# Attention and routed FFN on one core: the placement arithmetic of the routing moves from GpSimd to VectorE, and the last sixteen scatters go in two groups

**Profile.** The page is one execution under the profiler, slowest core; times in us unless marked ns, Lnnn a source line. Parts: engine busy times, 40 slices in busy tenths (PEclk is TensorE's granted clock), DMA queues, the critical chain, the costliest instruction groups (busy, mean ns, idle before and its releaser), DMA issues. The chain is left out here.

```text
span 2320.3 us, 49719 instructions
## 1 busy us (share of the span) xinstructions
PE 2174.2 (94%) x18066; PEld 1589.8 (69%) x18066; DVE 1776.5 (77%) x2439; ACT 1355.4 (58%) x1958; POOL 589.9 (25%) x565
## 2 busy tenths in 40 slices
PE   6989997998899799989979998999989999999999
PEld 5655664665566466556646655665679999999998
DVE  7969896896989689688968978889643555556775
ACT  6655664565566456656655665556533555556775
POOL 2160133116013401601240151032240032223222
PEclk9999998999999899989989998999999999999999
DMA  7225234422523442252244225213245445455783
GB/s 257 79 86 171 75 95 120 128 74 83 171 82 87 124 125 82 81 171 84 83 128 119 88 79 173 75 51 120 100 154 189 142 126 147 120 141 157 222 226 96
DMA packets 151603, 284.82 MB, mean 123 GB/s; under 512 B 33856, under 2 KB 79808, under 8 KB 149376
## 3 DMA queue, kind: packets, MB, share of 16 engines
q1 hardware_dynamic: 136000, 260.96, 36.6%
q0 software_dynamic: 15152, 21.15, 4.5%
q10 hardware_dynamic: 288, 0.26, 0.0%
HBM read 178.30 MB, written 69.93 MB: 107 GB/s over the span
## 5 line engine op out<-in xcount | busy, mean ns | idle before, releaser
L1139 ACT ACTIVATE probs<-scores 128x1024 f32<-128x1024 f32 x512 | 503.5, 1024 | 332.4 <-PE scores L838 320.7
L838 PE MATMUL scores<-q_split,k_split 64*128 64x512 f32 x3072 | 425.0, 402 | 87.7 <-ACT probs L1139 87.7
L972 PE MATMUL sum_ps<-probs,v_nat 128*64 128x512 f32 x2056 | 483.2, 605 | 11.5 <-DVE probs L1350 11.1
L1487 DVE TENSOR_TENSOR sums<-sums,probs 128x1024 f32<-128x1024 f32 x384 | 470.3, 1225 | 13.0 <-DVE probs L1350 0.5
L838 PEld LDWEIGHTS scores<-q_split,k_split 64*128 64x128 f32 x3072 | 286.7, 189 | 147.3 <-ACT probs L1139 94.8
L1350 DVE TENSOR_SCALAR probs<-probs 128x2048 f32<-128x2048 f32 x256 | 313.3, 1224 | 96.9 <-ACT probs L1139 96.1
L2068 PE MATMUL sum_ps<-down,hid_split 128*128 128x256 f32 x2640 | 354.6, 284 | 5.5 <-issue 5.4
L2068 PEld LDWEIGHTS sum_ps<-down,hid_split 128*128 128x128 f32 x2640 | 342.6, 192 | 21.8 <-issue 9.8
L2042 PE MATMUL scores<-xT,up 128*128 128x512 f32 (+1 forms) x1680 | 348.5, 349 | 0.5 <-issue 0.3
L972 PEld LDWEIGHTS sum_ps<-probs,v_nat 128*64 128x64 f32 x2056 | 137.1, 138 | 244.9 <-issue 196.6
L2206 DVE TENSOR_TENSOR hid_split<-hid,hid_split 128x512 fp32r<-128x512 f32 x204 | 141.1, 692 | 194.1 <-ACT hid_split L2132 189.6
(11 more groups left out here) (273 smaller groups left out, 2519.0 us busy)
## 6 DMA issues: line engine op xcount, KB each, us to landing
k_two<-k_two SPq DMA_DIRECT2D x252, 128.0 KB
w_all<-wpack SPq DMA_DIRECT2D x60, 512.0 KB, 4.5
raw<-L_ffn_routed_up SPq DMA_DIRECT2D x27, 1024.0 KB, 6.3
raw<-L_ffn_routed_down SPq DMA_DIRECT2D x27, 1024.0 KB, 5.8
rden<-rden_rows SPq DMA_DIRECT2D x128, 128.0 KB, 3.0
ctx_parts<-stage SPq DMA_DIRECT2D x28, 512.0 KB, 3.4
ctx_all<-ctx_parts SPq DMA_DIRECT2D x14, 1024.0 KB, 7.2
normedT<-stage SPq DMA_DIRECT2D x18, 512.0 KB, 3.4
```

The costliest lines, as they stand in the source:

```text
L838: last = pe.matmul(scores[j % 2][:, head], k_split[i][own, a, j * P:(j + 1) * P], q_split[i][own, m], start=n == 0, stop=n == 2)
L972: last = pe.matmul(sum_ps[64 * head:64 * head + 64, p % 2], v_nat[p // 2 % 2][:, j, cols:cols + 64], probs[:, j % PROBS, head], start=j == ...
L1139: act.activation(probs[:, j % PROBS], scores[j % 2][:], ACT.Exp, scale=float(HD) ** -0.5).then_inc(s_exp, 1)
L1487: v.tensor_tensor(to, to, probs[:, j % PROBS], ALU.add).then_inc(s_add, 1)
```

**Old kernel.**

- median of 3 executions: 2309.79 us (2309.04 to 2312.92)
- the profiled execution: 2322.06 us
- its span, first to last instruction: 2320.3 us
- PE busy: 2174.2 us, 94%
- DVE busy: 1776.5 us, 77%
- ACT busy: 1355.4 us, 58%
- POOL busy: 589.9 us, 25%
- mean granted TensorE clock: 0.975 of full speed

**Task.**

```python
# 1. cross attention of the normalized x on ctx (8 x 1024 x 256), 16 heads of 64
lat, ctx = layer_norm(_layernorm(x)), layer_norm(ctx_1024)
q, (k, v) = lat @ Wq, split(ctx @ Wkv)          # 256 -> 1024, 2048
k = apply_rope(k, cos, sin)
attn = softmax(clip(q k^T / 8, -11, 11))
x = x + (attn v) @ Wo + bo
# 2. FFN with one shared and eight routed experts, two of them for each row
xn = _layernorm(x)
probs = softmax(xn @ router_w)                   # 8 experts
gates = the two largest probs of a row, at their experts
x = x + gelu(xn @ shared_up) @ shared_down + xn
      + sum over e of gates[e] * (gelu(xn @ routed_up[e]) @ routed_down[e])
```

**Modification.**

- The ranks and the counts of experts go to two tiles, the counts as (expert, tile of rows), behind one column that holds the next free row (`r_count`, `r_next`). VectorE makes all running positions with one scan (`positions`, in front of `clip(0)` of slot 3) and the indices of both choices together (`indices`, behind `low_k` of slot 3), and there also the sum of the exponentials and its reciprocal.
- GpSimd keeps the row numbers and the first choice's number (`label_rows`, behind the root of slot 2), the two gates, and the eight scatters (`scatter_rows`, behind the root of slot 3).
- `first_choice` moves from the end of slot 0 to its head, `second_choice` from the end of slot 1 to the head of slot 2, both behind `low_q`.
- ScalarE's exponential of the logits moves from the end of slot 2 to behind the copy of the values.
- The mask goes: 2 * N / U = 4 lead units (U = 256 rows) are put in front of the regions, and the dummy rows of the first iteration go there.
- In the FFN the scatters of the second buffer wait for those of the first to land; VectorE no longer waits for the attention's scatters.

```diff
-        self.REG = self.B * self.N // self.U + 1
-        self.SPARE = self.E * self.REG
+        self.LEAD = 2 * self.N // self.U
+        self.REG = self.B * self.N // self.U + 1 + self.LEAD
+        self.SPARE = self.LEAD + self.E * self.REG
...
-        def route_scatter(b):
+        def label_rows(b):
+
             step[0] = 0
...
+            then(b, pool.tensor_scalar(xn_rows[:, :, D], xn_rows[:, :, D], float(N), None, ALU.add))
+            pool.wait_ge(s_rboth, b + 1)
+            pool.sem_inc(s_rpass, 1)
+            then(b, pool.tensor_scalar(xn_rows[:, :, D + 1], r_best[0], float(E), None, ALU.add))
+
+        def scatter_rows(b):
+            pool.wait_ge(s_rtot, b + 1)
+            then(b, pool.tensor_tensor(xn_rows[:, :, D + 2], r_less[:, :, E], r_rtot, ALU.mult))
+            pool.tensor_tensor(xn_rows[:, :, D + 3], r_rtot, xn_rows[:, :, D + 2], ALU.subtract).then_inc(s_rmeta, 1)
+            assert step[0] == META_STEPS, step[0]
+            pool.wait_ge(s_rmeta, b + 1)
+            pool.sem_inc(s_rpass, 1)
+            pool.wait_ge(s_ridx, b + 1)
+            pool.sem_inc(s_rpass, 1)
             for t in range(QT):
                 for n in range(2):
                     pool.indirect_dma_start(xs, bass.IndirectOffsetOnAxis(ap=r_idx[n][:, t:t + 1], axis=0),
                                             xn_rows[:, t], None).then_inc(s_rscat, 16)
...
+            if p == 2:
+                label_rows(b)
             if p == 3:
-                route_scatter(b)
+                scatter_rows(b)
...
             exps(4)
             evict("v")
+            if p == 2:
+                act.wait_ge(s_rmax, b + 1)
+                act.activation(r_less[:], r_less[:], ACT.Exp).then_inc(s_rexp, 1)
             exps(5)
...
-                act.activation(r_rank[:].rearrange("p n t e -> p (n t e)"), sum_ps[:, before_p % 2, 0:2 * QT * E], ACT.Copy).then_inc(s_rrank, 1)
+                ranks, counts = (sum_ps[:, before_p % 2, QT * E * n:QT * E * (n + 1)] for n in range(2))
+                act.activation(r_count[:, :, 1:], counts.rearrange("p (t e) -> p e t", e=E), ACT.Copy)
+                act.activation(r_rank[:].rearrange("p t e -> p (t e)"), ranks, ACT.Copy).then_inc(s_rrank, 1)
...
+        def positions(b):
+
+            v.wait_ge(s_rrank, b + 1)
+            then(b, v.tensor_tensor_scan(r_run[:].rearrange("p e t -> p (e t)"), keep, r_count[:].rearrange("p e t -> p (e t)"), 0.0, ALU.mult, ALU.add))
+            v.tensor_copy(r_next, r_run[:, :, QT])
+            then(b, v.tensor_tensor(r_pos[:], r_rank[:], r_run[:, :, 0:QT].rearrange("p e t -> p t e"), ALU.add))
+
+        def indices(b):
+
+            then(b, v.tensor_tensor(r_sel_all[:], r_sel_all[:], r_pos[:].unsqueeze(1).broadcast_to((P, 2, QT, E)), ALU.mult))
+            then(b, v.tensor_reduce(r_posf, r_sel_all[:], AX.X, ALU.add))
+            v.tensor_copy(r_idx_all[:], r_posf).then_inc(s_ridx, 1)
+            v.wait_ge(s_rexp, b + 1)
+            then(b, v.tensor_reduce(r_tot, r_less[:, :, 0:E], AX.X, ALU.add))
+            v.reciprocal(r_rtot, r_tot).then_inc(s_rtot, 1)
...
+            if p == 0:
+                first_choice(b)
+            if p == 2:
+                second_choice(b)
+            if p == 3:
+                positions(b)
             clip(0)
...
                 low_k((p + 1) % 2)
+            if p == 3:
+                indices(b)
...
             add_up(7)
-            if p == 0:
-                first_choice(b)
-            if p == 1:
-                second_choice(b)
...
-        for i in range(2):
             pool.wait_ge(s_scat[i], 16 * 2 * QT)
...
-        v.wait_ge(*att["scattered"])
```

More of the change, by code:

```diff
@@ L482, in attention @@
     lg = logits[:, 0:QT]
-    r_pos, r_tmp, r_both = (sb(f"r_{n}", [P, QT, E]) for n in ("pos", "tmp", "both"))
-    r_below = r_both
+    r_tmp, r_both = (sb(f"r_{n}", [P, QT, E]) for n in ("tmp", "both"))
+    r_below = r_pos = r_both
     r_less = sb("r_less", [P, QT, E + 1])
[L486 to L494, removed]
+    r_sel_all = sb("r_sel", [P, 2, QT, E])
+    r_sel = [r_sel_all[:, n] for n in range(2)]
+    r_rank = sb("r_rank", [P, QT, E])
+    r_count, r_run = sb("r_count", [P, E, QT + 1]), sb("r_run", [P, E, QT + 1])
+    r_next, r_keep = r_count[:, :, 0], sb("r_keep", [P, E, QT + 1])
+    r_few = sb("r_few", [P, 4, QT])
+    r_mx, r_tot = r_few[:, 0], r_few[:, 1]
+    r_best = [r_few[:, 2 + n] for n in range(2)]
+    r_rtot, r_posf = r_mx, r_rank[:, 0:2, 0:QT]
+    r_idx_all = sb("r_idx", [P, 2, QT], I32)
+    r_idx = [r_idx_all[:, n] for n in range(2)]
     scores = [ps(f"scores{i}", [P, 2, N]) for i in range(2)]
@@ L707, in gpsimd @@
         pool.memset(lg, 0.0)
-        pool.memset(r_neg_one, -1.0)
+        pool.memset(r_keep[:, :, 0], 0.0)
+        pool.memset(r_keep[:, :, 1:], 1.0)
         number(e_less[:], [[1, E]], -E, 0)
-        number(region[:], [[sh.REG * sh.U, E]], 0, 0)
-        number(r_next[:], [[sh.REG * sh.U, E]], 0, 0)
-        number(r_tok, [[1, QT]], 1 - 3 * N, QT)
+        number(region[:], [[sh.REG * sh.U, E]], sh.LEAD * sh.U, 0)
+        number(r_next[:, 2:], [[sh.REG * sh.U, E - 2]], (sh.LEAD + 2 * sh.REG) * sh.U, 0)
+        number(r_next[:, 0:2], [[sh.REG * sh.U, 2]], sh.LEAD * sh.U - 2 * N, 0)
         pool.wait_ge(s_tri, 1)
@@ L730, in gpsimd @@
         pool.wait_ge(s_zeroed, 3)
+        number(xn_rows[:, :, D], [[1, QT]], 1 - 3 * N, QT)
         def rstd(i, n):
@@ L747, in then @@
             ins.then_inc(s_rstep, 1)
-            pool.wait_ge(s_rstep, b * ROUTE_STEPS + step[0])
+            pool.wait_ge(s_rstep, b * META_STEPS + step[0])
             pool.sem_inc(s_rpass, 1)
[L751 to L755, removed]
@@ L784, in route_scatter @@
                                             xn_rows[:, t], None).then_inc(s_rscat, 16)
-            assert step[0] == ROUTE_STEPS, step[0]
         def slot(b, p):
@@ L1132, in scalar @@
         act.sem_inc(s_exp, 2)
-        act.sem_inc(s_rexp, 1)
         act.sem_inc(s_u, 1)
@@ L1423, in vector @@
         e_bc = e_less[:].unsqueeze(1).broadcast_to((P, QT, E))
+        keep = r_keep[:].rearrange("p e t -> p (e t)")
         def then(b, ins):
@@ L1970, in constants @@
             number(big_no, [[1, BIG], [0, E]])
-            number(u_at, [[REG, E]])
+            number(u_at, [[REG, E]], base=sh.LEAD)
             number(small_no, [[1, SMALL], [0, E]]).then_inc(s_const, 1)
```

31 lines of the change are left out of this document (4 added, 27 removed).

**Predicted.** TensorE sets the pace, but GpSimd's routing chain stalls it through VectorE and ScalarE each batch. 15.9 + 1.5 - 0.1 = 17.3 us a batch, times seven = 121 us; 2309.8 - 121 = 2189 us, range 2177 to 2222.

**Outcome.** The kernel now needs 4.9% less time.

The changed kernel takes **2196.14 us** in the median of four executions (2190.53 to 2201.85), the kernel before 2309.59 us beside it (2309.04 to 2312.92): a ratio of 0.9506, with a 95% interval of 0.9479 to 0.9533. The profiled execution took 2194.55 us with a span of 2192.7 us and a mean clock of 0.997. The forecast was 2189 us, with 2177 to 2222 as its range.

What follows compares the result with a forecast made beforehand.

Steps and rivals of the forecast that it cites:

- Part 1: Slots 4 and 5: GpSimd's chain no longer delays slot 4's inverse deviation; 15.9 us a batch gained, bounds 12.25 and 16.9.
- The lower bound, the stall alone: Slot 5: 12.25 us a batch gained, if TensorE's low clock and VectorE's catching up were another matter.
- Part 2: Slot 3: VectorE's eight new operations are hidden in its idle time before the two clips; cost 0, at worst 5.9 us.
- Rival B: Slots 3 to 5: VectorE becomes the bound, by 5.9 us a batch, 41 us in all; 2230 us, chance 0.05.
- Part 3: Slots 0 to 2: moving the choices to slot heads shortens slot 1; 1.5 us a batch gained, bounds 0 and 1.6.
- Part 4: Slot 2, ScalarE: the exponential's earlier place and two copies instead of one; cost 0.1 us a batch, at worst 0.5.
- Part 5: FFN tail: second eight scatters wait for the first; taken as 0, possibly 10.4 us gained or 3 us lost.
- D: FFN tail: the break between the scatter groups also mends the FFN stretch, 10 us more gained; 2179 us, chance 0.09.
- A: Loop: scatters beside a busy TensorE cost it 4.7 us a batch, 33 us in all; 2222 us, chance 0.17.
- C: Slots 3 and 4: slower scatters delay the root; 2331 us at 5 us each (0.02), 2224 at 3.4 us (0.04).

**Why the prediction was right, and where it was off.**

**Part 1, the chain.** Right in kind and size. In batches 2 to 5 slot 5 went from 37.78 us to 21.87, which is the 15.9 us of the term. That it fits so closely is in part luck. The 0.55 us for the context was batch 2's alone, where the others had 0.27 at most, and in batches 2 to 5 of the changed kernel this wait is gone; in its place stand the wait of 0.64 to 0.70 us for the clip, which no term of the prediction names, and 0.3 us of TensorE's own time (21.18 busy instead of 20.87). The scatters took 12.0 us, as their row of the last batch said. The margin for the root was 4.7 us, not 2.9. Over all seven batches the gain is 15.3 us, because of one step: "the wait for the next batch's context, 0.55 us, whose load is tied to this slot's value matmuls and so stays". The load stands in SyncE's queue behind the wait for the denominators' rows too. In the kernel before, `den` went out at 28.6 to 30.2 us of a slot of 38, early enough in nearly every batch; in a slot of 22 us it often comes after the value products, and the load and TensorE wait with it, by 2.1 us at most (2.3 in the repeated run). The experiment with the load ahead shows it. I had 0.4 us for this and for VectorE's addition; it is 1.0 us in the mean.

The term was also split in a way that the runs bear out only in part, a stall of 12.25 us and its clock and catching up. What scales is VectorE's wait: 2.2, 10.0 and 16.7 us of it cost 2.3, 8.9 and 15.9. The low clock brings the first of these to 3.8 in five batches and adds nothing that shows to the other two. The lower bound, the stall alone, doesn't fit the waits measured.

**Part 2, VectorE's eight operations.** Forecast 0, measured about 0.4 us of lateness in front of the second clip, some 0.3 us of it seen by TensorE. The product met GpSimd's low part and took 1.32 us, where I had allowed for that collision only as a bound. Rival B, at 5.9 us, was far too dear, but its kernel of truth is that VectorE is now the bound of slots 3 to 5: sixteen more operations cost more than their own length.

**Part 3, the choices**: 1.7 us a batch in slot 1 (forecast 1.5), shown by moving them back. **Part 4**: 0.15 us (forecast 0.1), of which the exponential's place makes 0.12. **Part 5**: 0, as forecast, and D with it.

**The sum.** 17.3 us a batch were forecast. Batches 2 to 5 gained 17.4 (203.92 to 186.52), all seven 16.3 in the mean (1427.3 less 1312.9, by seven). The missing 7 us lie in the late context loads of batches 0, 1 and 6, and in slots 0 and 6 of batch 0, each 1.6 us longer with a stretch of low clock. The prediction had none in the loop; the one in slot 6 comes of that batch's late context, and the one in slot 0 comes and goes with the execution, in either kernel. That is most of the difference between 2189 and 2196. Taking the 121 us from the median, not from the profiled execution, was right: that one's excess was an accident of the FFN.

**The rivals.** A rested on slot 4 of the last batch and on the FFN stretch. The loop's scatters cost nothing, and neither row was a price of scatters: with only the groups changed, the kernel before took 20.91 us in that slot instead of 25.61, with the same scatters. C fell by the measured pace, 1.5 us a scatter in the mean, and with it the 3.1 us that the Trainium skill (SBUF — State Buffer, the section on the bandwidth-pool intuition) gives for a transfer beside VectorE's tensor_copy. A later section of that page (Who interferes with whom) says that tensor_copy stalled the transfer and tensor_tensor, most of VectorE's work here, did not, and that tensor_scalar can hold the shared ports too. The trace agrees, and more closely than the mean shows. VectorE's clips are tensor_scalar:

```profile
513.29 1.22 DVE L1347 TENSOR_SCALAR probs<-probs 128x2048 f32<-128x2048 f32 x1
513.49 1.87 POOL L778 DMA_INDIRECT sorted_rows<-x_all,r_idx  x1 [0.30 <-issue]
...
519.41 1.22 DVE L1347 TENSOR_SCALAR probs<-probs 128x2048 f32<-128x2048 f32 x1
519.47 1.99 POOL L778 DMA_INDIRECT sorted_rows<-x_all,r_idx  x1 [0.30 <-issue]
```

In the loop's seven batches 14 of the 56 scatters begin while a clip runs and take 1.8 to 2.0 us; the other 42 take 0.96 to 1.22. In the kernel before none of the 56 begins in a clip, and the longest takes 1.17. So a clip costs a scatter some 0.9 us, and two of eight meet one.

The price in C was also too low: it took a wait of 8.3 us for 5 us a batch, and a wait of 10.0 cost 8.9.

**What to carry to other kernels.**

When a long chain is taken off an engine, ask which engine its delay passed through, and price the change by that engine's wait: here one us of VectorE's wait was about one us of the batch, with 1.5 us on top where TensorE's clock fell and VectorE had time to spare. Then look for the next order in each queue that the shorter slot tightens, the DMA queue above all: a load issued behind a wait for something unrelated was harmless in a slot of 38 us and late in one of 22. And put new small operations where the neighbour that shares their port is idle: the same product cost 0.23 us at one place and 1.32 at another.

**What the runs showed of the hardware.**

Small operations of GpSimd (128x4) take 0.22 us when VectorE idles or takes moments, and 1.0 to 2.3 us beside its clips, low parts and additions; VectorE's product of 128x64 takes 1.32 us beside GpSimd's low part and 0.23 alone. Scatters are less sensitive: 10.0 us for eight beside an idle VectorE, 12.0 beside a busy one, where only those that begin in a clip are long; the eight added in slot 6 took 13.2, and some of them were long without a clip, which stays open. The Trainium skill (SBUF — State Buffer, Who interferes with whom) has a port pair that VectorE in a two-port mode or GpSimd holds for a whole instruction while the other is fully blocked, and says that a VectorE instruction with two inputs in SBUF contends with GpSimd's reads. Durations of 1.1 and 2.3 us, about one and two of VectorE's operations long, agree.

In the last batch, the first code behind the loop, ScalarE stands for 3.73 us in the repeated run of the changed kernel, and TensorE for 3.15 us behind it:

```profile
1455.93 1.02 ACT L1134 ACTIVATE probs<-scores 128x1024 f32<-128x1024 f32 x1 [3.73 <-issue]
```

Nothing in the profile releases it; two packets of the instruction queues run at 1454.2 and 1454.3, within the pause. The Trainium skill (Runtime: NRT & Kernel Launch, Instruction fetch mechanics) says that a taken branch out of the code already fetched makes the engine wait for a fetch. ScalarE's last branch before the pause is at 1352.97, 99 us earlier, so this rule doesn't cover it, and what the pause is stays open. Slot 4 of the last batch takes 20.9 to 27.2 us in the fourteen profiles, 25.6 and 20.9 in the two with the loop of the kernel before, so that one execution's value of such a slot is no price of anything.
